# Retrieval of the first tile placed beside the attention of the second, and the second tile's heads split into two groups

## The chip, the cores and the metric

The program runs on the 8 cores of one Trainium2 chip. Every core runs the same instructions on its own 256 of the 2,048 tokens, and nothing is exchanged between cores. The metric is the device time of the slowest core in microseconds (us); lower is better.

## The reference, cut to what matters

Four layers run one after another on `x` (2 sequences, 1024 tokens, 256 channels), each with a residual and a layer norm ahead of it: a causal differential attention (8 heads, two softmaxes each), a gated feed-forward of width 1024, a retrieval, and a gated feed-forward of width 688 whose weights are looked up in a table of 16 values. The retrieval is what the change is about:

```python
Q = layernorm(hidden, g_state, b_state) @ Wq.T
K = (mn @ Wk.T).reshape(N, H, hd).transpose(1, 0, 2)
V = (mn @ Wv.T).reshape(N, H, hd).transpose(1, 0, 2)
xi = Q.reshape(B, S, H, hd).transpose(0, 2, 1, 3)
for _ in range(NUM_STEPS):   # 3
    scores = beta * xi @ K^T          # per head, 256 memory rows
    xi = entmax15(scores) @ V         # softmax-like weights, many of them zero
hidden + concat_heads(xi) @ Wo.T
```

`entmax15` needs a threshold for each row of scores. The kernel finds it by iteration in place of a sort, so each of the 3 steps is a chain of its own: scores, a first threshold, three better ones, weights, and the next state.

## The kernel before, in words

**Tiles and stages.** A core owns two tiles of 128 tokens, called t=0 and t=1 here. A first block of code (`prepare`) makes keys, values and queries of the attention, and keys and values of the retrieval memory. All the rest is `main_stages`: for each tile the attention, feed-forward 0 (`FeedForward`, width 1024), the retrieval (`RetrievalEnds` for its norm and output, `Retrieval` for a group of heads), and feed-forward 1 (width 688). The attention of t=1 sees twice as many keys as that of t=0. Beside these runs `LutWeights`, which looks up the weights of feed-forward 1 in 8 pieces, each a chain of VectorE (bits, L559), ScalarE and GpSimd (leaves, L578 and L571) and VectorE again (picks, L595 and L597). Feed-forward 1 needs all pieces.

**One retrieval step of a group of heads.** For each pair of heads TensorE makes the scores (`pe_scores`, L1053), VectorE takes the 8 largest and from these a start value (`dve_start`, L1062 to L1068), and ScalarE writes the shifted and clipped scores (`act_start`, L1075). Then come evaluations k = 0 to 3: VectorE takes moments of each pair (`dve_moments_of`, L1104), makes sums and a denominator of small vectors, one column for each head (`dve_sums`, `dve_denominator`, L1112 to L1126), while GpSimd makes a numerator and moves the threshold (L1132 to L1145). Between evaluations each head is clipped again at its new threshold, by ScalarE (`act_relus`, L1085) or by VectorE (`dve_relus`, L1095). After the last, TensorE transposes the weights (`pe_turn`, L1154), ScalarE squares them (`act_square`, L1160), TensorE forms the next state four heads at a time (`pe_retrieved`, L1037), and ScalarE copies it out (`act_state`, L1045). The small vectors wait for all heads of the group: a group has one threshold chain. Both tiles have one group of 8 heads. Of its 8 heads ScalarE clips all 8 in evaluations 1 to 3, and 6 in the last clip (`ACT_HEADS`, `ACT_WEIGHTS`).

**The order of the work.** Every engine runs its instructions strictly in program order. That order is written at build time by `engine_orders`, a planner that plays the work through with a cost for each part. Each of its streams (attention, lut, the ends of each tile, each retrieval group) is a fixed sequence on each engine. Of the stream heads that could start within `WINDOW` of the earliest, it takes the one with the longest chain still behind it, plus the stream's `URGENCY`, less `LATE` for each us that it would start later, plus `STAY` if the engine was last on that stream. Nothing of this is left at run time: where an instruction is not ready, all behind it on its engine wait.

**PSUM banks.** The attention uses banks 0 to 4. The retrieval of t=0 uses banks 5, 6, 7, and that of t=1 banks 0 to 3, each group cycling through its banks; `await_bank` waits until the reader of an earlier use has read.

## Time and profile before

| | us |
|---|---|
| three runs | 328.89, 328.97, 347.36 |
| median | 328.97 |
| the profiled execution, device time | 328.56 |
| its span on the slowest core (core 2) | 326.7 |
| spans of the 8 cores | 322.6 to 326.7 |

The span runs from the first to the last instruction of a core; the device time lies 1.9 us above it. TensorE shows 213.2 us busy, VectorE 196.2, ScalarE 184.0 and GpSimd 70.8. Times in the rows are us from the span's start.

### The profile page before, as it was taken

Reading aid. Unit: us, or ns where it says so; the run is one execution under the profiler, and the core shown is the slowest. Engines: PE = TensorE matmul, PEld = TensorE weight load, DVE = VectorE, ACT = ScalarE, POOL = GpSimd, SP = SyncE. Lnnn points to the kernel's source line nnn. Section 1 sums busy time; section 2 is a strip of 40 time slices with the busy share of each in tenths; the row PEclk is TensorE's granted clock in tenths of the full one; section 3 lists DMA queues with packets and bytes.
Section 4 is the critical chain, followed back from the end, with each engine's and each line's share of the span. In section 5 each row is a group of like instructions: output and inputs, shape, how many; then the busy total and the mean of one; then the engine's idle time right before and its main releaser. Section 6 shows DMA issues by size and latency. Waiting matters only on the chain.

```text
span 326.7 us, 4197 instructions; the slowest of 8 cores (322.6 to 326.7 us)
## 1 busy us (share of the span) xinstructions
PE 213.2 (65%) x1390; PEld 180.1 (55%) x1390; DVE 196.2 (60%) x538; ACT 184.0 (56%) x392; POOL 70.8 (22%) x181
## 2 busy tenths in 40 slices
PE   0029578789999999899990008950039900089996
PEld 0028466477877777798890008940039800089984
DVE  1054396583555736767389994499992799941211
ACT  0031443737555464551357999667998579993210
POOL 7313507003305032153200121001230001210000
PEclk9999997979999999999998556995559975579999
DMA  7479970000000000000000000000000000000000
GB/s 174 102 242 302 283 246 2 0 2 2 0 2 0 2 0 3 0 2 0 0 3 0 0 1 0 2 0 0 1 1 2 0 0 1 1 0 2 2 13 20
DMA packets 9206, 11.54 MB, mean 35 GB/s; under 512 B 2096, under 2 KB 7648, under 8 KB 9184
## 3 DMA queue, kind: packets, MB, share of 16 engines
q1 hardware_dynamic: 7648, 10.42, 10.5%
q10 hardware_dynamic: 1536, 0.86, 1.1%
q8 instruction: 11, 0.18, 0.2%
q14 instruction: 11, 0.09, 0.1%
HBM read 11.01 MB, written 0.26 MB: 34 GB/s over the span
## 4 chain that ended last, share of the span: by engine, by line
PE 48%; ACT 16%; DVE 11%; POOL 2%; issue 1%; POOLq 0%
ACT r_over L1085 14%; PE banks L664 12%; PE banks L842 7%; DVE r_stats L1104 7%; PE banks L694 6%; PE banks L1037 5%; PE banks L1154 5%; PE banks L1053 3%; PE banks L865 3%; ACT r_scores L1075 3%; PE banks L937 2%; PE banks L1025 2%; POOL r_rv L911 1%; DVE r_top L1062 1%; PE banks L668 1%
## 5 line engine op out<-in xcount | busy, mean ns | idle before, releaser
L1085 ACT ACTIVATE r_over<-r_scores,r_nt 128x256 f32<-128x256 f32 x180 | 73.5, 495 | 13.8 <-POOL r_nt L1141 13.1
L1154 PE MATMUL banks<-ident,r_over 128*128 128x128 f32 x96 | 16.7, 342 | 76.2 <-ACT r_over L1085 76.2
L1154 PEld LDWEIGHTS banks<-ident,r_over 128*128 128x128 f32 x96 | 14.9, 180 | 78.0 <-issue 77.3
L664 PE MATMUL banks<-qT,kT 128*128 128x256 f32 (+3 forms) x192 | 42.3, 360 | 3.0 <-PEq L77 3.0
L1104 DVE BATCH_NORM_STATS2 r_stats<-r_over 128x6 f32<-128x512 f32 x72 | 44.2, 676 | 0.0
L664 PEld LDWEIGHTS banks<-qT,kT 128*128 128x128 f32 x192 | 31.2, 196 | 10.6 <-issue 6.6
L678 ACT ACTIVATE probs<-banks 128x896 f32<-128x896 f32 (+2 forms) x24 | 19.4, 810 | 27.2 <-PE banks L668 16.8
L1062 DVE MAX8 r_top<-banks 128x8 f32<-128x256 f32 x48 | 18.0, 417 | 17.7 <-PE banks L1053 17.7
L1132 POOL TENSOR_TENSOR r_s_sq<-r_s 128x8 f32<-128x8 f32 x24 | 4.8, 200 | 104.0 <-DVE r_s L1116 104.0
L571 POOL TENSOR_SCALAR lut_leaf<-lut_bit,lut_delta,lut 128x536 f32<-128x536 int32 x32 | 24.9, 793 | 0.0
L1037 PE MATMUL banks<-r_scores,r_V 128*128 128x128 f32 x192 | 22.9, 276 | 0.0
L1075 ACT ACTIVATE r_scores<-banks,r_start 128x256 f32<-128x256 f32 x48 | 18.8, 470 | 7.1 <-DVE r_start L1068 7.1
L1037 PEld LDWEIGHTS banks<-r_scores,r_V 128*128 128x128 f32 x192 | 22.5, 194 | 0.1
L1053 PE MATMUL banks<-r_K,r_xi 128*128 128x256 f32 x96 | 22.4, 379 | 0.0
L597 DVE COPY_PREDICATED lut_leaf<-lut_bit,lut_leaf 128x536 f32<-128x536 int32 x32 | 22.4, 753 | 0.0
L571 POOL TENSOR_SCALAR idx<-lut_bit,lut_delta,lut 128x536 f32<-128x536 int32 x8 | 6.3, 793 | 69.1 <-DVE lut_bit L559 69.1
L694 PE MATMUL banks<-probs,V 128*64 128x256 f32 (+3 forms) x192 | 21.0, 341 | 0.0
L852 ACT ACTIVATE ffn_gate<-banks 128x256 f32<-128x256 f32 (+2 forms) x16 | 5.4, 354 | 26.0 <-PE banks L842 26.0
L578 ACT ACTIVATE lut_leaf<-lut_bit,lut,lut_delta 128x536 f32<-128x536 int32 x24 | 18.6, 823 | 1.0 <-DVE lut_bit L559 1.0
L1053 PEld LDWEIGHTS banks<-r_K,r_xi 128*128 128x128 f32 x96 | 17.5, 190 | 2.0
L597 DVE COPY_PREDICATED idx<-lut_bit,lut_leaf 128x536 f32<-128x536 int32 x24 | 18.0, 748 | 0.0
L1104 DVE BATCH_NORM_STATS2 r_stats<-r_scores 128x6 f32<-128x512 f32 x24 | 15.9, 694 | 0.8 <-ACT r_scores L1075 0.6
(142 smaller groups left out, 389.5 us busy)
## 6 DMA issues: line engine op xcount, KB each, us to landing
x_ctx<-in_x_ctx SPq DMA_DIRECT2D x4, 256.0 KB, 6.9
w_gate<-in_w_gate SPq DMA_DIRECT2D x1, 1024.0 KB, 13.0
w_up<-in_w_up SPq DMA_DIRECT2D x1, 1024.0 KB, 15.8
w_down<-in_w_down SPq DMA_DIRECT2D x1, 1024.0 KB, 18.1
r_wq<-in_Wq SPq DMA_DIRECT2D x1, 1024.0 KB, 20.1
r_wo<-in_Wo SPq DMA_DIRECT2D x1, 1024.0 KB, 17.0
idx<-in_gate_idx SPq DMA_DIRECT2D x1, 688.0 KB, 11.5
idx<-in_up_idx SPq DMA_DIRECT2D x1, 688.0 KB, 13.1
```

The costliest lines, as they stand in the source:

```text
L571: pool.tensor_scalar(self.leaf_of(n, k), self.bit[0][:, :], self.delta[:, k:k + 1], pairs[:, k, 0:1], ALU.mult, ALU.add)\
L597: dve.copy_predicated(self.leaf_of(n, left), self.bit[k][:, :], self.leaf_of(n, left + (1 << k - 1)))\
L664: last = pe.matmul(out, g.kT[:, grp, kt * P:(kt + 1) * P], g.qT[:, grp, row, :, (t + 1) * P - w:(t + 1) * P], start=True, stop=not diagonal)
L694: last = pe.matmul(sums[:, :, P - w:P], g.V[:, kt, self.PAIR * hp + j, :], self.probs[:, number % 2, j, at:at + 2 * w].rearrange("p (s q) ...
L842: last = pe.matmul(self.ps[0:r, self.banks[n % len(self.banks)], (2 * part + j) * P:(2 * part + j + 1) * P], w[:, kc, f * P:f * P + r], se ...
L1037: last = pe.matmul(self.ps[:, self.bank(*use), j * P:(j + 1) * P], self.g.r_V[:, c, h * RD:(h + 1) * RD], self.wT[:, (4 * quad + j) * MC + ...
L1053: last = pe.matmul(self.ps[:, self.bank("scores", s, pair), j * MEM:(j + 1) * MEM], self.xi[:, h, :], self.g.r_K[:, self.heads[h], :], sta ...
L1062: dve.max(out=self.top[:, 2 * pair + j, :], in_=self.ps[:, self.bank("scores", s, pair), j * MEM:(j + 1) * MEM])\
L1075: act.activation(self.S[:, h, :], self.ps[:, self.bank("scores", s, pair), j * MEM:(j + 1) * MEM], ACT.Relu, bias=self.vec["start"][:, h:h ...
L1085: act.activation(self.over[:, h, :], self.S[:, h, :], ACT.Relu, bias=self.vec["nt"][:, h:h + 1]).then_inc(self.act_relu, 1)
L1104: dve.bn_stats(self.stats[:, h:h + 2, :].rearrange("p a b -> p (a b)"), over[:, h:h + 2, :].rearrange("p a b -> p b a")).then_inc(self.sta ...
L1154: last = pe.transpose(self.ps[:, self.bank(*use), (h % 2 * MC + c) * P:(h % 2 * MC + c + 1) * P], self.over[:, h, c * P:(c + 1) * P], self ...
```

## The change

It has three parts.

- The second tile's 8 heads become two groups of 4, each with thresholds, small vectors, semaphores and order of its own. In a group of 4 ScalarE clips 3 heads and VectorE 1 in evaluations 1 to 3, and each 2 in the last clip. Both groups of t=1 take their banks from one list, in the order of their uses in TensorE's program.
- The planner's costs are replaced by others, it keeps track of banks while it plans and not ahead of it, and its urgencies are new: the attention becomes the most patient stream (25.5 becomes -44.8), the table look-up is no longer the last one (-83.4 becomes 3.6), and the streams of both tiles change too. So the orders of all engines are new.
- The output product of the retrieval (`pe_out`) waits for the states of all heads before its first half, where each half had waited for its own four heads.

No operation of the first tile is added or removed; of the second tile's, the small vectors are made per group.

```diff
-HEAD_GROUPS = ((range(0, RH),),) * QT
+HEAD_GROUPS = ((range(0, RH),), (range(0, RH // 2), range(RH // 2, RH)))
 ACT_HEADS = {RH: 8, RH // 2: 3}
 ACT_WEIGHTS = {RH: 6, RH // 2: 2}
...
-GROUP_BANKS = (((5, 6, 7),), ((0, 1, 2, 3),))
+RETRIEVAL_BANKS = ((5, 6, 7), (0, 1, 2, 3))
...
     def pe_out(self, pe, quad):
-        group, of_group = [(group, n) for group in self.groups for n in range(group.QUADS)][quad]
-        pe.wait_ge(group.xi_ready, STEPS * group.QUADS + of_group + 1)
+        if quad == 0:
+            for group in self.groups:
+                pe.wait_ge(group.xi_ready, (STEPS + 1) * group.QUADS)
...
     def bank(self, *use):
-        return self.banks[self.uses.index(use) % len(self.banks)]
+        return self.banks[self.ends.uses.index((self.n, *use)) % len(self.banks)]
...
-COLUMN = 4 / 2400
-LATENCY = 0.15
+N128, N256 = 0.228, 0.455
+LATENCY = 0.12
+SMALL, POOL_SMALL = 0.205, 0.285
+CLIP, EVACUATE, MOMENTS = 0.406, 0.53, 0.615
...
-URGENCY = {"lut": -83.4, 0: 21.7, (0, 0): 19.2, "attention": 25.5, 1: 15.1, (1, 0): 11.1}
-LATE = 7.0
-
-STAY = {"pe": 0.0, "act": 30.0, "dve": 30.0, "pool": 0.0}
+URGENCY = {"lut": 3.6, "attention": -44.8, 0: 0.9, 1: -0.2, (0, 0): 7.5, (1, 0): -4.7, (1, 1): -12.5}
+LATE = 30.0
+
+STAY = {"pe": 0.0, "act": 2.0, "dve": 5.0, "pool": 0.0}
...
+    def needs(engine, what):
+        held = bank_of(what) if engine == "pe" else None
+        if held is None:
+            return after[engine, *what]
+        stage, banks, _ = held
+        return after[engine, *what] + readers.get(stage, [])[-banks:-banks + 1 or None] * (len(readers.get(stage, [])) >= banks)
...
-    for group in ends[0].groups + ends[1].groups:
-        group.uses = [(step[0], *step[3:]) for step in order["pe"] if step[0] in Retrieval.READERS
-                      and group is retrieval[step[1]][step[2]]]
+    for t in range(QT):
+        ends[t].uses = [(step[2], step[0], *step[3:]) for step in order["pe"] if step[0] in Retrieval.READERS and step[1] == t]
```

## Rows read from the trace of the kernel before

**Rows 1.** The page, part 1: busy time, share of the span, instructions
```profile
PE 213.2 (65%) x1390; PEld 180.1 (55%) x1390; DVE 196.2 (60%) x538; ACT 184.0 (56%) x392; POOL 70.8 (22%) x181
```

**Rows 2.** Windows; columns: window, length, busy PE, PEld, DVE, ACT, POOL, clock, DMA
```profile
66.00:98.00 32.00, 31.53 (x238) 24.66 (x238) 18.16 (x41) 17.51 (x26) 6.22 (x8) 0.95 0.01 2
98.00:125.00 27.00, 27.00 (x186) 19.47 (x182) 15.29 (x36) 15.71 (x22) 7.79 (x10) 1.00 0.00 1
125.00:161.00 36.00, 33.38 (x257) 29.96 (x256) 22.04 (x55) 13.96 (x26) 13.16 (x24) 1.00 0.00 1
161.00:289.70 128.70, 52.50 (x337) 48.58 (x336) 103.82 (x301) 105.52 (x254) 18.54 (x90) 0.72 0.00 1
289.70:326.70 37.00, 34.43 (x240) 30.45 (x238) 6.18 (x18) 10.85 (x26) 1.47 (x4) 1.00 0.03 8
```

**Rows 3.** Timeline of single engines in a retrieval step: where TensorE and VectorE idled
```profile
197.27 3.65 PE L1154 MATMUL banks<-ident,r_over 128*128 128x128 f32 x16 [25.55 <-ACT r_over L1085]
206.79 0.76 DVE L1062 MAX8 r_top<-banks 128x8 f32<-128x256 f32 x2 [6.58 <-PE banks L1053]
```

**Rows 4.** Timelines and chain: ends of attention, feed-forward 0 and norm, both tiles
```profile
97.43 0.42 DVE L765 SCALAR_TENSOR_TENSOR X<-banks,X 128x256 f32<-128x256 f32 x1 [1.46 <-PE banks L758]
...
129.23 1.24 PE banks L694 x16
...
136.66 0.42 DVE X L765
...
147.69 1.78 PE banks L842 x16
149.47 0.88 PE banks L865 x4
150.37 0.43 DVE X L873
...
157.17 3.84 PE banks L1025 x32
```

**Rows 5.** Timelines: ScalarE's table load, small vectors, and the first clips of t=0
```profile
133.09 1.28 ACT L852 ACT_TABLE_LOAD   x1
134.38 0.72 ACT L852 ACTIVATE ffn_gate<-banks 128x256 f32<-128x256 f32 x2
...
170.13 0.17 DVE L1112 TENSOR_TENSOR r_mean_sq<-r_stats 128x8 f32<-128x8 f32 x1
...
171.40 3.30 ACT L1085 ACTIVATE r_over<-r_scores,r_nt 128x256 f32<-128x256 f32 x8 [2.35 <-POOL r_nt L1141]
```

**Rows 6.** Groups by line on VectorE: busy us, mean ns, idle before
```profile
L1104 DVE BATCH_NORM_STATS2 r_stats<-r_over 128x6 f32<-128x512 f32 x72 | 44.2, 676 | 0.0
L1062 DVE MAX8 r_top<-banks 128x8 f32<-128x256 f32 x48 | 18.0, 417 | 17.7 <-PE banks L1053 17.7
L1112 DVE TENSOR_TENSOR r_mean_sq<-r_stats 128x8 f32<-128x8 f32 x24 | 4.1, 169 | 0.8
L1126 DVE RECIPROCAL r_rden<-r_den 128x8 f32<-128x8 f32 x24 | 4.9, 203 | 1.0 <-DVE r_den L1122 0.3
L1095 DVE TENSOR_SCALAR r_over<-r_scores,r_nt 128x256 f32<-128x256 f32 x12 | 3.5, 337 | 1.2 <-POOL r_nt L1145 1.2
```

**Rows 7.** Short windows around a fall and a rise of TensorE's clock
```profile
176.00:178.00 2.00, 0.00 (x0) 0.00 (x0) 1.93 (x4) 1.59 (x5) 0.00 (x0) 0.77 0.00 0
...
200.00:202.00 2.00, 2.00 (x16) 2.00 (x15) 0.21 (x1) 1.65 (x4) 0.00 (x0) 0.76 0.00 0
```

**Rows 8.** Chain and timeline: pieces of a step's end and of the program's end
```profile
204.58 1.31 PE banks L1154 x12
...
208.92 1.79 PE banks L1037 x16
...
295.02 3.46 PE banks L937 x16
...
307.98 0.42 DVE L945 TENSOR_TENSOR X<-X,banks 128x256 f32<-128x256 f32 x1 [0.89 <-PE banks L937]
```

More of the change, by code:

```diff
@@ L1181, in attention_parts @@
     cols = lambda t, hp, n: 2 * sum(2 * width(t, kt) for kt in units_of(t)[n])
+    scores = lambda t, hp, n: cols(t, hp, n) * 0.00172 + sum(0.16 if kt >= KPQ * t else 0.06 for kt in units_of(t)[n])
     taken, late = [], []
@@ L1238, in ends_parts @@
     for out, (n, quad) in enumerate(quads):
-        yield "pe", ("out", t, out), 4 * C * COLUMN, [("act", "retrieved", t, n, STEPS - 1, quad)]
+        yield "pe", ("out", t, out), 4 * N256, [("act", "retrieved", t, n, STEPS - 1, quad) for n, quad in quads]
     yield "dve", ("out", t), 0.35, [("pe", "out", t, len(quads) - 1)]
@@ L1246, in retrieval_parts @@
     for quad in range(quads):
[L1247 to L1248 removed]
+        yield "pe", ("queries", *at, quad), 8 * N128, [("act", "norm", t)]
+        yield "act", ("queries", *at, quad), EVACUATE, [("pe", "queries", *at, quad)]
     for s in range(STEPS):
@@ L1288, in lut_parts, with bank_of @@
         if n >= LutWeights.EARLY:
-            yield "dve", ("lut_bits", n), 1.4, []
+            yield "dve", ("lut_bits", n), 1.75, []
             for k in range(half):
                 yield "pool", ("lut_leaf", n, k), 0.8, [("dve", "lut_bits", n)]
-                yield "act", ("lut_leaf", n, half + k), 0.6, [("dve", "lut_bits", n)]
+                yield "act", ("lut_leaf", n, half + k), 0.8, [("dve", "lut_bits", n)]
         for k in range(1, LutWeights.BITS):
-            yield "dve", ("lut_pick", n, k), 0.1 + 0.63 * (LutWeights.LEAVES >> k), \
+            yield "dve", ("lut_pick", n, k), 0.1 + 0.74 * (LutWeights.LEAVES >> k), \
                 [("pool", "lut_leaf", n, half - 1), ("act", "lut_leaf", n, 2 * half - 1)]
-def bank_order(parts):
-    uses = {Attention: [], Retrieval: []}
-    for engine, what, cost, after in parts:
-        for stage, used in uses.items():
-            if engine == "pe" and what[0] in stage.READERS:
-                banks = len(Attention.SLOTS) if stage is Attention else len(GROUP_BANKS[what[1]][what[2]])
-                before = used[-banks:-banks + 1 or None] if len(used) >= banks else []
-                after = after + [(stage.READERS[use[0]], *use) for use in before]
-                used.append(what)
-        yield engine, what, cost, after
+def bank_of(what):
+    if what[0] in Attention.READERS:
+        return "attention", len(Attention.SLOTS), (Attention.READERS[what[0]], *what)
+    if what[0] in Retrieval.READERS:
+        return what[1], len(RETRIEVAL_BANKS[what[1]]), (Retrieval.READERS[what[0]], *what)
+    return None
 def engine_orders():
@@ L1318, in engine_orders @@
     for name, parts in streams.items():
-        for engine, what, time, builds_on in bank_order(parts):
+        for engine, what, time, builds_on in parts:
             part, queue = (engine, *what), queues.setdefault((name, engine), [])
@@ L1343, in engine_orders @@
         for (name, engine), queue in queues.items():
-            part = (engine, *queue[0])
-            if all(before in end for before in after[part]):
+            befores = needs(engine, queue[0])
+            if all(before in end for before in befores):
                 load = TABLE_LOAD if engine == "act" and TABLE.get(queue[0][0], table) != table else 0.0
-                start[name, engine] = load + max([free[engine], *(end[before] + LATENCY * (before[0] != engine) for before in after[part])])
+                start[name, engine] = load + max([free[engine], *(end[before] + LATENCY * (before[0] != engine) for before in befores)])
         first, engine = min((at, engine) for (name, engine), at in start.items())
@@ L1356, in engine_orders @@
             table = TABLE.get(what[0], table)
+        if engine == "pe" and bank_of(what):
+            readers.setdefault(bank_of(what)[0], []).append(bank_of(what)[2])
         order[engine].append(what)
```

64 lines of the change are left out of this document (31 added, 33 removed).

## The prediction

> **What bounds the kernel now.** Start with the busy times [rows 1]. No engine is busy for more than 65% of the span, so the question is which engine or chain ends each stage. The windows by stage answer it [rows 2]. From 66 to 161 TensorE is the bound: it is busy 27.0 of 27 us and 33.4 of 36, while VectorE has 18.2 of 32, 15.3 of 27 and 22.0 of 36. This is the attention of both tiles, then feed-forward 0 of both. From 161 to 289.7 the two retrievals run in step with each other. VectorE (103.8 us) and ScalarE (105.5) are both about 81% busy there, and TensorE 41%. The timeline shows what keeps them from 100% [rows 3]: TensorE stands still for 25.6 us in each of the three steps, then works in one burst of transposes, state products and scores, and VectorE in turn idles 6.6 us at once for the first scores. From 289.7 on, TensorE alone does the end of both tiles: 34.4 us busy of 37.
>
> So the engines are loaded one after another. The change puts the first tile's retrieval, VectorE and ScalarE work, under the second tile's attention, TensorE work, and leaves one tile's ending where there were two. The price is more VectorE work and a later second tile. I make the sum as: when does VectorE's work get going, how much of it is there, how densely does it run, and what follows its last threshold.
>
> **Start of the first tile's retrieval.** The attention alone feeds TensorE up to X of t=0, at 97.85 in both kernels [rows 4]. In the kernel before feed-forward 0 of t=0 then waits until the attention is over; now the attention is the patient one. Feed-forward 0 is 4 times 1.78 + 0.88 = 10.6 us of TensorE [rows 4], with some 3 us of norm ahead, a table load, and gates between: I take 17 us, up to 115. Norm and start of the retrieval take 6.8 us (X at 150.37, queries at 157.17, rows 4), then a quad of queries and the first scores come: the first VectorE work of the retrieval is at about 125, where it was at 162.
>
> **VectorE work from 125 on.** Before: 22.0 + 103.8 + 6.2 = 132.0 us [rows 2]. Added:
> - The second tile makes its small vectors 24 times where it made them 12 times. A set is three operations of 0.17 us and one of 0.20 [rows 6], 0.71 us, though each now has 4 columns and not 8. No row shows 4 columns. The lower bound is half, the upper the row itself. I take the row, because the 8-column operation is so short that columns can hardly be most of it: 12 x 0.71 = 8.5 us (lower end 0: 24 sets at half the time).
> - Clips by VectorE: 10 heads a step (1 x 2 groups x 3 evaluations, and 2 x 2 in the last) in place of 2, so 24 more of 0.337 us [rows 6]: 8.1 us. ScalarE loses these 24 of 0.41 us (8 in 3.30, [rows 5]), 9.9 us.
>
> To be taken off: the part that lies behind the last threshold, half of the 6.2 us of the last window since only one tile ends there now (3.1); and t=0's feed-forward 0 and norm on VectorE, which move ahead of 125 (3.1). Left: 132.0 + 8.5 + 8.1 - 3.1 - 3.1 = 142 us. The moments, the largest item with 0.68 us a pair, and the maxima stay as many.
>
> **How densely it runs.** The kernel before reaches 103.8 / 128.7 = 0.81 in its retrieval stage [rows 2]. The new stage has two parts.
>
> From 125 until the second tile is there only t=0's retrieval, the rest of the look-up and small things run on VectorE. The second tile comes late: TensorE has 32 us of attention left at 98 (to 130.5, rows 4), and before it is done, 10.6 us of feed-forward 0 and some 7 of queries and scores of t=0. At full density that ends near 148. Each first-tile product that cuts in, and each exp that waits behind clips on ScalarE, costs density, so I take 0.85 and 157. X of t=1 comes 6.6 us after its attention ([rows 4]: 130.5 to 137.1), feed-forward 0 takes 17, and the norm 6.8: the second tile's queries start at about 188, where the kernel before has both tiles in their retrieval from about 161 on. One step of a lone group of 8 takes about 33 us: three evaluations of 5.7 (clips 3.3, last moments 0.7, small vectors and thresholds 1.6, of which [rows 5] shows 1.27 for the shorter first one), and 16 for transposes, states, scores, maxima, first moments. With attention and look-up in between I take 38, so t=0 has done 1.6 steps by 188. A tile's step is 103.8 / 6 = 17.3 us of VectorE, so that is 28 us, and with 12 us of look-up and 7 of attention, feed-forward and norm 47 us in 63: density 0.75.
>
> After 188 three chains want VectorE: t=0 and the two groups of t=1. Alone, t=0 would ask for 17.3/33 = 0.52 of it and each group of t=1 for about 11.4 in a chain of 24, 0.47. Together that is more than it has, so density is near 1 until t=0 is through, and perhaps 0.88 for the last one or two steps of the two groups by themselves. I take 0.94 for the remaining 95 us: 101 us, to 289. Over all, 142 us in 164 is a density of 0.87.
>
> **What follows the last threshold.** In the kernel before it is 37 us [rows 2]. For a group of 4 alone: two clips 0.8, transposes of the last pair 0.44 (0.109 each at full clock, rows 8), square 0.6, states of four heads 1.79, copy 0.6, the output product of 8 heads 3.46 [rows 8], and 1.2 for the hops between: 8.9 us. From X after the retrieval of the later tile (307.98, rows 8) to the end of the span, the kernel before takes 18.7 us. It has 4.5 us of waits for the other tile's products in them, so 14.2. Sum 23 us. That `pe_out` now waits for all heads is inside this: all 3.46 us stand behind the last state, where half could have gone before (1.7 us). For t=0 the same edit hides behind other work.
>
> **The sum.** Device time = 125 + 142 / density + 23 + 1.9 (what lies around the span) = 149.9 + 142 / density. At 0.87 it is 313 us. Against the profiled 328.56 that is 15 less, 4.7%; the median of the runs is 0.4 above the profiled one.
>
> **ScalarE** is not the bound by this sum: it has 105.5 us in the retrieval stage before and loses 9.9. It gets more table loads. The trace shows one in the main stages, 1.28 us, with the gate starting 0.01 us after it [rows 5]. Now feed-forward 0 of t=0 cuts into the exps: at least two more loads (2.6 us), and up to eight more (10 us) if exps and gates alternate. Only those ahead of a gate are on the path, some 2 us, inside the 17 taken for feed-forward 0.
> The Trainium skill ("ScalarE: Activation LUTs", "What ACT_TABLE_LOAD costs") gives a further drain of about 1.38 us for each switch and, under "Rules for kernel authors", asks to do all functions of one set before switching, which this change stops doing. The row shows the load without such a drain; by the page two to eight more switches would hold ScalarE 5 to 21 us, by the row 2.6 to 10. Either would delay the exps of the attention most of all.
>
> **The rivals.**
> - *The late second tile eats the gain.* Density stays at the 0.81 of before: 149.9 + 175 = 325 us, no change. For it: the second tile starts some 25 us later, and in 125 to 188 a lone chain cannot fill VectorE. Against it: what held 0.81 were the joint TensorE bursts, and three chains out of step cover these.
> - *Slower: orders fixed at build time, now with more chains in each.* VectorE's list mixes moments, maxima, small vectors and picks of up to four streams. Where the true times depart from the planner's, an instruction that is not ready holds all behind it, three chains at once. Its price: the 24 sets of small vectors of t=1 and the 12 of t=0 are the places, since each ends a chain that others wait for; 0.7 us of stall at each of the 36 is 25 us on top of the 164, a density of 0.75, and a time of 339 us. It decides from 0.765 down. For it: picks of 0.75 us come in runs of up to four ahead of a clip or a moment. Against: the kernel before is ordered in the same way and shows hardly any idle between evaluations (0.0 us before 72 moments, rows 6).
> - *TensorE's clock.* The granted clock fell to half after TensorE stood idle (0.77 in 176 to 178) and came back some 4 us after the burst of 197 had begun [rows 3, 7]. At half clock 16 transposes took 3.65 us (197.27); at full clock 12 took 1.31 [rows 3, 8]. In the second tile's steps TensorE now works in short pieces with gaps, and may stay at 1.2 GHz. Then each group's chain is longer by 1.79 (states) + 0.9 (scores) + 0.4 (transposes) a step, 9 us in three, and the ending by 3.5 (output) and some 3: 15 us, or 328 us. For it: this mean of 0.72 in the stage. Against: where VectorE is the bound, slower chains hide.
> The Trainium skill ("TensorE: Matmul & The Clock Gate", "HAM oscillation — how this bites in real kernels") states that bursts with waits between them start cold each time; the fall and rise of these rows agree, and its rule speaks for this rival.
> - *Better than forecast.* Density 0.95: 299 us. It needs t=0's retrieval to run nearly as fast as alone, and the look-up to fill its gaps.
>
> **How the numbers follow.** About 2% is what a measurement of this kernel can tell from no change: faster is below 322.4 (density above 0.82), slower above 335.6 (below 0.765). Forecast with its own better end: 0.57. Late second tile: 0.22. Clock: 0.07. Stalls in the orders: 0.14. So faster 0.57, same 0.29, slower 0.14. The range goes from the density of 0.95 (299) to that of 0.77 (334), which takes in the two rivals of no change and leaves most of the slow one out. The lower end of the small vectors' cost would take 10 us off VectorE and also lies inside.
>
> **What would show it.** In the profile after: the retrieval's maxima (L1062) first at about 125; t=1's queries at about 188; t=0's output product well before the end; VectorE busy 210 to 214 us in all, and 0.9 or more busy in the stretch where both tiles retrieve; 23 us from the last threshold to the end; 36 clips on VectorE and 156 on ScalarE; three to nine table loads in the main stages. Wrong would be: maxima first after 135, second tile's queries after 200, waits of VectorE for small things all over the late stage, or a clock of 0.5 through the second tile's steps with TensorE on the chain.

## The result, and the profile after

The kernel after takes 335.77 us (median of four executions, 335.47 to 337.45) where the kernel before takes 328.93 beside it: a ratio of 1.023, 95% interval 1.017 to 1.030. Forecast were 313 us and a range up to 334. The change makes the kernel slower by about 2%; the time lies 2 us outside the range. In some executions several cores show a lower granted clock than the rest and a longer span; where that left too few comparable executions of an experiment, I give no ratio and compare single cores whose clock is near that of the kernel before, which says less than a ratio does.

The profiled execution took 337.45 us, its span (core 7) is 335.4. The busy times, on the page of the kernel after:

```profile
PE 234.2 (70%) x1390; PEld 193.8 (58%) x1390; DVE 211.9 (63%) x610; ACT 180.0 (54%) x372; POOL 83.6 (25%) x226
```

VectorE's 211.9 us are inside the 210 to 214 that the forecast gave, so the amount of work was right [rows 1]. The windows by stage say where it is spread (columns: the stretch, its length, busy time of TensorE, its weight loads, VectorE, ScalarE and GpSimd, granted clock, DMA share):

```profile
66.00:98.00 32.00, 30.14 (x217) 23.70 (x218) 18.20 (x41) 17.59 (x27) 6.19 (x8) 0.89 0.01 2
...
125.00:161.00 36.00, 28.67 (x205) 22.01 (x204) 28.23 (x75) 26.29 (x55) 8.37 (x19) 0.97 0.00 1
161.00:188.00 27.00, 20.32 (x110) 18.39 (x109) 16.45 (x48) 16.55 (x35) 5.96 (x13) 0.72 0.00 1
188.00:220.00 32.00, 23.72 (x150) 21.15 (x150) 24.34 (x74) 21.37 (x51) 7.25 (x27) 0.89 0.00 1
220.00:250.00 30.00, 16.35 (x72) 13.55 (x71) 24.24 (x82) 18.48 (x45) 5.18 (x24) 0.77 0.00 1
250.00:280.00 30.00, 9.56 (x47) 8.09 (x48) 26.40 (x83) 20.24 (x49) 8.48 (x39) 0.60 0.00 1
280.00:307.20 27.20, 19.23 (x122) 17.12 (x121) 20.28 (x67) 17.09 (x40) 7.06 (x32) 0.91 0.00 1
307.20:335.40 28.20, 24.37 (x152) 20.41 (x150) 5.45 (x16) 5.25 (x14) 0.78 (x3) 0.96 0.03 10
```

Beside [rows 2]: VectorE now has 28.2 us of work in 125 to 161 where it had 22.0, and the ending is 28 us long in place of 37. Both are what the change was to bring. But in between no window reaches a density of 0.9: 16.5 of 27, 24.3 of 32, 24.2 of 30, 26.4 of 30. A narrower cut at the second tile's last query product shows the two parts of the forecast:

```profile
125.00:200.25 75.25, 56.12 (x356) 46.37 (x354) 53.36 (x141) 50.49 (x108) 17.16 (x43) 0.86 0.00 1
200.25:307.20 106.95, 61.73 (x342) 53.94 (x343) 86.58 (x283) 69.53 (x162) 25.14 (x111) 0.79 0.00 1
205.40:307.20 101.80, 56.59 (x313) 48.79 (x312) 83.52 (x274) 67.23 (x157) 23.39 (x107) 0.79 0.00 1
```

From 125 to the last threshold VectorE works 53.4 + 86.6 = 139.9 us (forecast: 142) in 182.2, a density of 0.77 (forecast: 0.87). Up to the second tile's queries it is 0.71, and with both tiles' retrievals under way 0.81 to 0.82 (forecast: 0.94).

The second of these stretches has two parts itself. The first tile's last threshold comes at 274.8, and from there on only the two groups of t=1 are left:

```profile
205.40:274.80 69.40, 33.72 (x171) 28.50 (x169) 59.99 (x196) 45.78 (x108) 16.32 (x75) 0.73 0.00 1
274.80:307.20 32.40, 22.86 (x142) 20.29 (x143) 23.53 (x78) 21.45 (x50) 7.07 (x33) 0.92 0.00 1
```

With three chains VectorE is 0.86 busy (forecast: near 1), with the two groups by themselves 0.73 (forecast: perhaps 0.88).

How little the overlap did shows best over the whole stretch from X of t=0 to the last threshold, first in the kernel before and then in the kernel after:

```profile
97.85:289.05 191.20, 112.38 (x775) 97.47 (x772) 140.66 (x389) 134.80 (x300) 39.49 (x124) 0.81 0.00 1
100.33:307.25 206.92, 142.01 (x866) 120.00 (x863) 155.29 (x462) 136.93 (x292) 53.00 (x171) 0.84 0.00 1
```

The stretch grew by 15.7 us and VectorE's work in it by 14.6. Its density was 0.74 and is 0.75, so what was added came on top, and the shorter ending gave back 9 us of it.

The timeline of the stretch in which t=1's attention ends (start, duration, engine, line; in brackets the idle time ahead and what ended it):

```profile
156.96 0.55 PE L694 MATMUL banks<-probs,V 128*64 128x128 f32 x8 [2.80 <-ACT probs L678]
...
160.48 3.65 PE L1154 MATMUL banks<-ident,r_over 128*128 128x128 f32 x16 [1.77 <-ACT r_over L1085]
160.66 0.35 DVE L731 SCALAR_TENSOR_TENSOR y_tok<-y_maps,neg_lambda 128x128 f32<-128x128 f32 x1
...
163.92 4.71 PE L1037 MATMUL banks<-r_scores,r_V 128*128 128x128 f32 x32
...
168.47 2.76 PE L1053 MATMUL banks<-r_K,r_xi 128*128 128x256 f32 x12
...
169.54 0.76 DVE L1062 MAX8 r_top<-banks 128x8 f32<-128x256 f32 x2 [7.14 <-PE banks L1053]
...
171.07 0.38 PE L740 MATMUL banks<-ident,y_tok 128*128 128x128 f32 x2
...
177.22 0.37 DVE L765 SCALAR_TENSOR_TENSOR X<-banks,X 128x256 f32<-128x256 f32 x1
```

`y_tok` is ready at 161.0, but its two transposes (L740) stand behind t=0's transposes, states and scores in TensorE's order, and start at 171.07; X of t=1 comes 20 us after the last attention product where it came 6.6 after it [rows 4]. In the same place VectorE is without work for 7.14 us. The queries of t=1 then start here, forecast for 188:

```profile
200.25 5.38 PE L1025 MATMUL banks<-r_hid_T,r_wq 128*128 128x128 f32 x32 [0.90 <-ACT r_hid_T L929]
```

What VectorE waited for from 205.4 to 307.2 (the view of waits: total us, times, the longest):

```profile
DVE r_top L1062 <- PE banks L1053: 9.1, 4, 2.8
DVE r_stats L1104 <- ACT r_over L1085: 3.6, 2, 2.7
DVE r_over L1095 <- POOL r_nt L1141: 0.6, 2, 0.5
DVE r_stats L1104 <- ACT r_scores L1075: 0.5, 1, 0.5
DVE r_over L1095 <- POOL r_nt L1145: 0.4, 1, 0.4
```

Half of its idle 18.3 us (101.8 less 83.5) is still the wait for first scores that [rows 6] show for the kernel before (17.7 us there, in three steps of two tiles in step). Three chains did not cover it. And the groups by line that answer to [rows 6] and to the costs of the clock:

```profile
L1104 DVE BATCH_NORM_STATS2 r_stats<-r_over 128x6 f32<-128x512 f32 x72 | 47.2, 691 | 7.6 <-ACT r_over L1085 6.5
L1095 DVE TENSOR_SCALAR r_over<-r_scores,r_nt 128x256 f32<-128x256 f32 x36 | 11.4, 337 | 2.8 <-POOL r_nt L1145 2.1 <-POOL r_nt L1141 0.6
L1112 DVE TENSOR_TENSOR r_mean_sq<-r_stats 128x4 f32<-128x4 f32 (+1 forms) x36 | 6.0, 166 | 1.2
L1085 ACT ACTIVATE r_over<-r_scores,r_nt 128x256 f32<-128x256 f32 x156 | 66.3, 498 | 25.2 <-POOL r_nt L1145 20.1 <-POOL r_nt L1141 5.0
L1037 PE MATMUL banks<-r_scores,r_V 128*128 128x128 f32 x192 | 31.0, 332 | 8.2 <-ACT r_scores L1160 8.2
```

Moments waited 0.0 us before and wait 7.6 now. A state product takes 332 ns in the mean where it took 276.

So, by dates, the 24.3 us between the forecast's span (313 less 1.9) and the real one are: 12 us by which the second tile's queries are late, 7 by which the stretch from there to the last threshold is longer (107.0 for 100, as 125 + 142/0.87 is 288), and 5 in the ending (28.2 for 23). In the forecast's own terms, with the measured work at its two densities, they are: 4 us for 0.71 in place of 0.75 up to the second tile's queries (75.3 for 71), 15 for 0.81 in place of 0.94 behind them (107.0 for 92), and the same 5.

### The profile page after: what moved, and what is told of

Same layout as the page of the kernel before. It is cut to its first block, busy times and chain, and to the rows that moved or that the text cites. A ratio compares the mean times of both kernels' runs of the same rounds, so it can differ in the third digit from the quotient of the medians.

```text
span 335.4 us, 4359 instructions; the slowest of 8 cores (328.3 to 335.4 us)
## 1 busy us (share of the span) xinstructions
PE 234.2 (70%) x1390; PEld 193.8 (58%) x1390; DVE 211.9 (63%) x610; ACT 180.0 (54%) x372; POOL 83.6 (25%) x226
## 4 chain that ended last, share of the span: by engine, by line
PE 39%; DVE 20%; ACT 10%; POOL 5%; issue 5%; POOLq 0%
PE banks L842 9%; PE banks L664 8%; DVE r_stats L1104 8%; ACT r_over L1085 7%; PE banks L1037 6%; DVE r_top L1062 4%; PE banks L865 3%; PE banks L694 3%; PE banks L1025 3%; PE banks L1154 2%; PE banks L1053 2%; POOL r_rv L911 2%; ACT r_scores L1160 1%; DVE r_bound L1065 1%; DVE r_s L1116 1%
## 5 line engine op out<-in xcount | busy, mean ns | idle before, releaser
L1085 ACT ACTIVATE r_over<-r_scores,r_nt 128x256 f32<-128x256 f32 x156 | 66.3, 498 | 25.2 <-POOL r_nt L1145 20.1
L1104 DVE BATCH_NORM_STATS2 r_stats<-r_over 128x6 f32<-128x512 f32 x72 | 47.2, 691 | 7.6 <-ACT r_over L1085 6.5
L664 PE MATMUL banks<-qT,kT 128*128 128x256 f32 (+3 forms) x192 | 43.8, 369 | 4.2 <-PEq L77 3.0
L1154 PE MATMUL banks<-ident,r_over 128*128 128x128 f32 x96 | 16.5, 325 | 32.7 <-ACT r_over L1085 26.6
L1132 POOL TENSOR_TENSOR r_s_sq<-r_s 128x4 f32<-128x4 f32 (+1 forms) x36 | 7.2, 199 | 122.1 <-DVE r_s L1116 122.1
L1037 PE MATMUL banks<-r_scores,r_V 128*128 128x128 f32 x192 | 31.0, 332 | 8.2 <-ACT r_scores L1160 8.2
L1037 PEld LDWEIGHTS banks<-r_scores,r_V 128*128 128x128 f32 x192 | 29.4, 242 | 10.2 <-issue 7.6
L1154 PEld LDWEIGHTS banks<-ident,r_over 128*128 128x128 f32 x96 | 13.2, 167 | 35.7 <-issue 35.1
L1053 PE MATMUL banks<-r_K,r_xi 128*128 128x256 f32 x96 | 23.7, 391 | 3.0 <-ACT r_xi L1045 2.6
L1045 ACT ACTIVATE r_xi<-banks 128x512 f32<-128x512 f32 x16 | 9.4, 597 | 16.6 <-PE banks L1037 15.5
L694 PEld LDWEIGHTS banks<-probs,V 128*64 128x64 f32 x192 | 11.2, 137 | 10.1 <-ACT probs L678 4.6
## 6 DMA issues: line engine op xcount, KB each, us to landing
r_wq<-in_Wq SPq DMA_DIRECT2D x1, 1024.0 KB, 18.5
```

The source lines that it names most:

```text
L664: last = pe.matmul(out, g.kT[:, grp, kt * P:(kt + 1) * P], g.qT[:, grp, row, :, (t + 1) * P - w:(t + 1) * P], start=True, stop=not diagonal)
L694: last = pe.matmul(sums[:, :, P - w:P], g.V[:, kt, self.PAIR * hp + j, :], self.probs[:, number % 2, j, at:at + 2 * w].rearrange("p (s q) ...
L1037: last = pe.matmul(self.ps[:, self.bank(*use), j * P:(j + 1) * P], self.g.r_V[:, c, h * RD:(h + 1) * RD], self.wT[:, (4 * quad + j) * MC + ...
L1053: last = pe.matmul(self.ps[:, self.bank("scores", s, pair), j * MEM:(j + 1) * MEM], self.xi[:, h, :], self.g.r_K[:, self.heads[h], :], sta ...
L1085: act.activation(self.over[:, h, :], self.S[:, h, :], ACT.Relu, bias=self.vec["nt"][:, h:h + 1]).then_inc(self.act_relu, 1)
L1104: dve.bn_stats(self.stats[:, h:h + 2, :].rearrange("p a b -> p (a b)"), over[:, h:h + 2, :].rearrange("p a b -> p b a")).then_inc(self.sta ...
```

## The experiments

The theories are: the late second tile sets the end (A in the expectations); TensorE's clock does, with stalls (B); VectorE's load, to which the groups added, does (C); the fixed orders, misjudged by the planner's prices, do (D).

**The second tile earlier (e1).** The last parts of the attention go ahead of everything else:

```diff
-        ... way[engine, *queues[key][0]] + URGENCY.get(key[0], 0.0) - LATE * ...
+        ... way[engine, *queues[key][0]] + urgency(key[0], queues[key][0]) - LATE * ...
+def urgency(stream, what):
+    return HURRY if what[0] in ("attn_turn", "attn_yT", "attn_out") else URGENCY.get(stream, 0.0)
```

> Edit: in the planner the closing parts of the attention (turn, yT, output) get urgency +100 in place of -44.8; all else as in the changed kernel. Theory A (the late second tile is what costs): X of t=1 is ready about 7 us after the last attention product, not 20 us after it, the second tile's queries start near 190 and not 200, and all that follows moves with them: 326 to 329 us. Theory B (the dense part after 200 is slow by itself, through TensorE's clock and stalls): the earlier start only makes the three chains share VectorE for longer, the first tile ends later, and the time stays at 333 to 338 us.

Measured: 338.11 us, ratio 1.028 (1.022 to 1.033), no better than the kernel after. The edit did its work: on core 0, X of t=1 comes at 159.2 where it comes at 172.0 in the kernel after, and its last query product starts at 191.8 for 199.9. But the stretch from there to the last threshold grew by more (core 0):

```profile
191.80:303.80 112.00, 56.74 (x313) 49.27 (x313) 90.33 (x292) 75.29 (x177) 25.32 (x117) 0.75 0.00 1
```

VectorE had 90.3 us left there in place of 83.5, at nearly the same density (0.81 for 0.82), and the stretch takes 112.0 us for 101.8. Theory A falls for this edit: what is gained at the start is lost, most of it as VectorE's work that has not been done by then. It is not cleared for every order; the table below comes back to it.

**The clock held up (e2, e9, e10, e12).** From the second tile's queries on, TensorE makes four idle products of the identity with itself behind each threshold, into columns that nobody reads:

```diff
+                elif what == "warm":
+                    group = retrieval[n][at[0]]
+                    pe.wait_ge(ends[1].hid_ready, KC)
+                    pe.wait_ge(group.nt_ready, at[1] * EVALS + at[2] + 1)
+                    for _ in range(WARM):
+                        pe.matmul(ps[:, 4, 256:384], g.ident[:, :], g.ident[:, :], start=True, stop=True)
```

> Edit: after each new threshold, from the second tile's queries to its output product, TensorE also makes 4 idle products of the identity into an unused part of bank 4 (0.9 us at full clock); all orders are those of the changed kernel. Theory B, clock: the granted clock in 200 to 312 rises from about 0.78 towards 1.0, L1037 falls from 332 ns a product to about 280, and the time falls by 5 to 10 us, to 326 to 331. Rival: TensorE is off the path there, or the idle products stand in the way of real ones: clock up or not, the time stays within 2 us of the changed kernel or rises.

Measured: 331.82 us, ratio 1.010 (1.003 to 1.017), 4 us less than the kernel after; the spans of all cores are 326.8 us in the mean, for 330.3. The windows and the states' group show that the clock is what changed:

```profile
220.00:250.00 30.00, 19.08 (x130) 16.75 (x131) 26.17 (x89) 20.98 (x49) 5.66 (x28) 0.97 0.01 1
250.00:280.00 30.00, 22.95 (x151) 20.49 (x151) 25.48 (x77) 21.95 (x51) 7.50 (x35) 0.86 0.00 1
```

```profile
L1038 PE MATMUL banks<-r_scores,r_V 128*128 128x128 f32 x192 | 24.5, 284 | 3.7 <-ACT r_scores L1161 3.7
```

The granted clock is 0.97 and 0.86 where it was 0.77 and 0.60, and a state product takes 284 ns for 332. The same edit on top of e1:

> Edit: both the closing parts of the attention at urgency +100 and the 4 idle products after each threshold from the second tile's queries on. If the earlier second tile of the first experiment was worth something that the clock took back (0.872 there against 0.886), it shows now: 322 to 328 us, below the 331.8 of the idle products alone. If the start of the second tile does not set the end, 331 to 336 us.

Measured: 334.6 us, ratio 1.017 (1.010 to 1.024). So the early second tile is worth nothing with the clock held, either. On the order of before with one group (e4, below):

> Edit: the idle products in the kernel with one group and the urgencies of before (326.6 us without them). Here TensorE's work comes in three long bursts, and only the first some 4 us of each run at half clock, so the theory that scattered TensorE work is what makes the clock dear in the changed kernel expects little: 323 to 327 us, a gain of 0 to 3. If any kernel with retrieval stages gains the same 4 us or more from a held clock, the clock does not tell the two orders apart: 319 to 323 us.

Measured: 327.95 us, ratio 0.998 (0.994 to 1.002), beside 0.988 for e4 without them. In the order of before they gave nothing back. They did little to the clock there: in the retrievals it is 0.72 with them and 0.67 without, so this run does not price it. With ten products in place of four:

> Edit: 10 idle products after each threshold in place of 4, in the changed kernel. If 4 already hold the clock, more only stands in the way: 2.2 us at each of some 30 places, 333 to 345 us. If the clock still fell between them (0.77 to 0.89 in two stretches), it now stays at full: 327 to 331.

Measured: 357.9 us, ratio 1.089 (1.082 to 1.096): 22 us more than the kernel after, and above what was expected. The idle products then stand in the way of the real ones.

**Groups and urgencies (e3, e4, e6).** One edit gives the second tile one group; another puts the planner's urgencies back to those of the kernel before and keeps its new costs.

```diff
-HEAD_GROUPS = ((range(0, RH),), (range(0, RH // 2), range(RH // 2, RH)))
+HEAD_GROUPS = ((range(0, RH),),) * QT
```

```diff
-URGENCY = {"lut": 3.6, "attention": -44.8, 0: 0.9, 1: -0.2, (0, 0): 7.5, (1, 0): -4.7, (1, 1): -12.5}
-LATE = 30.0
-STAY = {"pe": 0.0, "act": 2.0, "dve": 5.0, "pool": 0.0}
+URGENCY = {"lut": -83.4, 0: 21.7, (0, 0): 19.2, "attention": 25.5, 1: 15.1, (1, 0): 11.1, (1, 1): 11.1}
+LATE = 7.0
+STAY = {"pe": 0.0, "act": 30.0, "dve": 30.0, "pool": 0.0}
```

> Edit: both tiles have one group of 8 heads; the planner, its costs and its urgencies are those of the changed kernel. This is the overlap without the groups. Theory A: the first tile's steps and the second tile's start stay as in the changed kernel, VectorE has 16 us less to do, but when the second tile is alone it has one chain of 33 us a step: 335 to 345 us. Rival (the extra VectorE work of the groups costs more than their overlap gives): 322 to 330 us.

Measured: 333.63 us, ratio 1.013 (1.006 to 1.020), in neither of the two ranges. It is 2 us below the kernel after, and the intervals of the two ratios overlap.

> Edit: one group of 8 heads for each tile, and urgencies, LATE and STAY of the kernel before; costs, bank tracking and the wait of the output product as changed. Both theories: attention first, then both retrievals in step, 327 to 332 us, the time of the kernel before. Rival: the new costs or the wait for all heads cost something by themselves: above 333 us.

Measured: 326.57 us, ratio 0.988 (0.983 to 0.993). This is the order of before with the change's new prices and without its groups and its early first tile, and it is 1.2% faster than the kernel before.

> Edit: the second tile in two groups as in the changed kernel, but urgencies, LATE and STAY of the kernel before. With the other three this fills the table of groups by order. If the groups are what costs, this is above the one-group run with the same urgencies (326.6) by 8 to 15 us, since 16 us of VectorE work come on top in a stage that VectorE fills. If the order is what costs, it is within 4 us of 326.6.

Measured: the lowest two of four are 346.1 and 346.9 us, with spans of 339 to 344 in the first; the others are above 358. That is some 20 us above e4, and more than was expected. Between the kernel after and e3 it is 2.

Neither pair prices the groups alone, because the planner writes another order when there are two groups. X of t=1 comes 63 us behind X of t=0 in e6 and 39 in e4, and 77 in the kernel after and 64 in e3. What the pairs do show is that no gain of the groups is to be seen. With one group the change's urgencies, which place the first tile's retrieval early, cost 7 us (e3 against e4) where the forecast had a gain.

**Less work for VectorE (e5, e7).** ScalarE clips all heads of the second tile's groups:

```diff
-ACT_HEADS = {RH: 8, RH // 2: 3}
-ACT_WEIGHTS = {RH: 6, RH // 2: 2}
+ACT_HEADS = {RH: 8, RH // 2: 4}
+ACT_WEIGHTS = {RH: 6, RH // 2: 4}
```

> Edit: in a group of 4 ScalarE clips all 4 heads (it was 3, and 2 in the last clip), VectorE none. Theory C (VectorE's own clips cost more than their 0.34 us, since the moments after one start only 0.47 us after it): VectorE has 10 us less to do than the changed kernel and the time falls by 5 to 10 us, to 326 to 331. Theory B (the clock and TensorE's chains alone): ScalarE's clips get longer by one head a round, the chain of a group with them, and the time stays within 3 us of 335.8.

Measured: 336.21 us, ratio 1.018 (1.010 to 1.026), as the kernel after. But most cores were granted a clock of 0.82 to 0.83 here, where the kernel after has 0.88, so the time alone does not decide. The parts (core 0 of the run, at 0.85):

```profile
198.60:298.00 99.40, 64.19 (x318) 55.56 (x318) 77.38 (x246) 78.43 (x185) 21.48 (x107) 0.68 0.00 1
298.00:330.70 32.70, 28.27 (x147) 23.34 (x146) 4.92 (x14) 6.08 (x16) 0.77 (x3) 0.77 0.03 9
```

VectorE has 6.1 us less in the joint stretch, the stretch is 2.4 us shorter, and the ending is 4.5 us longer, at a clock of 0.77 in place of 0.96. In two executions core 0 kept a mean clock of 0.884, and its spans are 324.1 and 324.2, where core 0 of the kernel after has 326.7 to 332.2. These two readings say that VectorE's clips may cost some 5 us. With the idle products as well:

> Edit: both, the clips of groups of 4 all on ScalarE and the 4 idle products after each threshold from the second tile's queries on. If the clock and VectorE's clips are two separate costs, their gains add: the gain of the idle products (4 us) and that of the clips, 322 to 328 us. If they are one slack seen twice, no better than the better of the two.

Measured: 338.72 us, with some cores at 0.79 to 0.88. The others, at 0.92 to 0.95, have spans of 320 to 329 us, 323.9 in the mean; e2 has 321 to 332 and 326.8, and the kernel after 330.3. The stretch from the last query product of t=1 to the last threshold, in e7 (core 1) and then in e2 (core 0):

```profile
202.20:297.30 95.10, 78.49 (x543) 72.36 (x543) 77.98 (x247) 78.34 (x186) 21.51 (x107) 0.93 0.00 1
```

```profile
202.90:302.00 99.10, 76.56 (x535) 69.52 (x534) 83.90 (x275) 67.98 (x158) 23.26 (x107) 0.95 0.00 1
```

At nearly the same clock, 5.9 us less of VectorE's work made it 4.0 us shorter. So Theory C explains 3 to 5 us, and on these cores the gains of the clips and of the clock add: 6 us together, which brings them to the 324.5 that the cores of the kernel before have in the mean.

**The planner's prices and one place in the order (e13, e14).**

```diff
-            yield "pe", ("scores", *at, s, pair), 2 * N256, [states]
+            yield "pe", ("scores", *at, s, pair), (2 * N256 * (1 + t)), [states]
-                yield "dve", ("relus", *at, s, k, pair), 0.28 * min(2, 2 * pair + 2 - act_heads), [threshold]
+                yield "dve", ("relus", *at, s, k, pair), 0.28 * min(2, 2 * pair + 2 - act_heads) + 0.35, [threshold]
...
```

> The kernel after with its planner told two things that its own trace shows: a clip on VectorE keeps the values from being read for 0.35 us more (the 0.47 us between a clip and the moments that read it), and the second tile's queries, scores and states cost TensorE double, as at the lower level of the clock. All fixed orders are written anew from these prices; nothing is computed otherwise. Theory D (misjudged prices put ScalarE and VectorE in orders in which a ready clip stands behind a copy that waits for TensorE, and that is most of the 15 us between 200 and 307 us): 322 to 327 us. Rival (three chains of thresholds, each as long as its own steps, set the end in any order that keeps two groups): 332 to 338 us.

Measured: 351.5 us beside 346.7 for the kernel before, two times that do not compare with those above. The two cores at 0.876 and 0.896 of the profiled execution have spans of 330.8 and 327.4; the kernel after has 328.3 to 335.4 at 0.876 to 0.887. From t=0's first query product to the last threshold they take 177.5 and 176.3 us, for 179.5. That is the rival's case with 2 or 3 us for Theory D, if anything.

The trace after has a place that looks like D at its plainest, on ScalarE:

```profile
298.82 0.57 ACT L1160 ACTIVATE r_scores<-banks 128x512 f32<-128x512 f32 x1
303.01 0.60 ACT L1045 ACTIVATE r_xi<-banks 128x512 f32<-128x512 f32 x1 [3.62 <-PE banks L1037]
303.50 1.29 ACT L1085 ACTIVATE r_over<-r_scores,r_nt 128x256 f32<-128x256 f32 x3
```

The three clips have had their threshold since 301.37 (GpSimd's L1145 at 301.17, 0.20 long) and stand behind a copy that waits for TensorE. The edit moves such copies behind the other group's clips:

```diff
+    acts = order["act"]
+    for i in range(len(acts) - 1, -1, -1):
+        if acts[i][0] == "retrieved" and acts[i][1] == 1:
+            j = i + 1
+            while acts[j][0] == "relus" and acts[j][1] == 1 and acts[j][2] != acts[i][2]:
+                j += 1
+            acts.insert(j - 1, acts.pop(i))
```

> The kernel after with one change in ScalarE's order alone: each copy of the second tile's new states goes behind the clips of the other group that directly follow it, so that the wait of 3.62 us at 303.0 us of the trace after, in which three ready clips stood, goes. Theory D: 3 to 6 us less than the kernel after (330 to 333 us), as these places recur in each step. Rival (the copy's own group is as late, so what the one group gains the other loses): 334 to 338 us.

Measured: 350.8 us beside the same 346.7; the cores at 0.880 and 0.882 of the profiled execution have spans of 327.9 and 331.9, and 177.6 to 178.0 us from first query to last threshold, 1.5 to 2 us less than the kernel after. ScalarE's waits from 205 on, first in the kernel after (to 307), then in e14 (core 6, to 303):

```profile
ACT r_xi L1045 <- PE banks L1037: 12.9, 4, 3.7
ACT r_over L1085 <- POOL r_nt L1145: 10.9, 11, 1.9
...
ACT r_over L1085 <- POOL r_nt L1141: 1.1, 2, 0.6
```

```profile
ACT r_over L1085 <- POOL r_nt L1145: 14.1, 12, 2.0
...
ACT r_over L1085 <- POOL r_nt L1141: 4.4, 3, 3.3
ACT r_xi L1045 <- PE banks L1037: 2.1, 4, 0.7
```

The wait for the states fell from 12.9 to 2.1 us, and the waits for thresholds rose from 12.0 to 18.5. The visible stall is gone, and most of it has become another. Theory D falls as the main cause, for these prices and this place; that another order is much better is what the next runs show.

**Another order (e8, e11, e15, e16).** A third set of urgencies, with e1's priority for the attention's last parts and one group:

```diff
+URGENCY = {'lut': -158.3, 0: 26.4, (0, 0): 27.1, 'attention': -0.5, 1: 2.9, (1, 0): -1.0}
+LATE = 60.0
+HURRY = 88.4
+STAY = {"pe": 0.0, "act": 0.0, "dve": 2.0, "pool": 0.0}
```

> Edit: one group of 8 heads for each tile, and other urgencies (lut -158.3, attention -0.5, t=0 26.4 and 27.1, t=1 2.9 and -1.0, closing parts of the attention 88.4, LATE 60, STAY 0 and 2): feed-forward 0 of t=0 and its norm come before the second tile's attention is done, so the two retrievals run some 30 us apart instead of 8, and neither is beside the attention for long. Theory: the gain is in keeping the two retrievals half a step apart, with TensorE's burst of one under VectorE's work of the other, without extra VectorE work: 315 to 324 us. Rival: any order with a clock at half and chains out of step loses what it gains: 326 to 333 us.

Measured: 334.74 us (322.74 to 335.94) beside 330.46, with cores at 0.82 to 0.85 in each execution. The others, at 0.886 to 0.923, have spans of 310 to 316 us, in four executions all four cores of a die; the kernel before has 320 to 330 at 0.87 to 0.88.

> The eight heads of the second tile in one group, the new prices and bank tracking, and the third set of urgencies, run again in more rounds, since its undisturbed cores had spans of 310 to 316 us. If those spans are its own: 313 to 321 us and a ratio near 0.96 to the kernel before. If the disturbance belongs to this order: 328 to 335 us again, ratio 1.00 to 1.02.

Measured: 335.52 us, beside 346.7 for the kernel before. Again cores at 0.78 to 0.86 set the times, and the cores at about 0.90 have 310 to 317 us. The first case of this expectation holds for these spans, the second for the times. So this order gains some 11 us over the kernel before on cores that kept their clock, but in no execution did all eight keep it. With the four idle products:

> Edit: the idle products in the one-group kernel with the other urgencies (its cores with a clock of 0.89 to 0.91 had spans of 310 to 315 us). With a held clock in the second tile's steps all cores should come to 308 to 314 and the run to 312 to 318 us, unless cores are still held down by something that idle products do not lift, as in its slow runs: then 325 to 335.

Measured: 324.44 us, ratio 0.990 (0.981 to 0.998), in neither range. All cores of the profiled execution are at 0.894 to 0.904, with spans of 319.7 to 321.6. That is some 7 us above the cores of e8 and e15 at about the same clock, so the idle products cost something here. And with two groups:

> The third set of urgencies (that of e8, e11 and e15, whose undisturbed cores had spans of 310 to 318 us with one group) with the second tile's heads in two groups as in the kernel after, the second group with the urgency of the first. The second tile's queries come some 30 us earlier than in the kernel after. If the two groups cost as much here as in the order of before (some 20 us between e4 and e6): spans of 330 to 338 us on undisturbed cores. If they cost as little as in the order of the kernel after (2 us between e3 and after): 312 to 320 us. If a second chain helps once both tiles are in step: below 310 us.

Measured: 342.44 us, ratio 1.041 (1.035 to 1.047), spans of 335 to 340. Here too the urgencies give another order when there are two groups (X of t=1 comes 65 us behind that of t=0, and 51 in e15; the queries come 8 us earlier than in the kernel after, not 30), so this is no measure of the groups alone either. Its VectorE waited 17.4 us at only four places for first scores in the joint stretch, as its two groups ran in step with each other.

**One number over all of them.** The stretch from the last query product of t=1 to the last threshold, and VectorE's work in it (windows of one core, at a mean clock of 0.86 to 0.90, of 0.85 in e5 and e6 and 0.94 in e2):

| kernel | us | VectorE busy | density |
|---|---|---|---|
| after | 101.8 | 83.5 | 0.82 |
| e1 earlier second tile | 112.0 | 90.3 | 0.81 |
| e2 four idle products | 99.1 | 83.9 | 0.85 |
| e3 one group | 111.5 | 86.0 | 0.77 |
| e4 one group, order of before | 118.0 | 97.4 | 0.83 |
| e5 clips on ScalarE | 99.4 | 77.4 | 0.78 |
| e6 two groups, order of before | 116.9 | 93.2 | 0.80 |
| e13 other prices | 100.1 | 84.2 | 0.84 |
| e14 clips first | 100.5 | 83.7 | 0.83 |
| e15 one group, third order | 111.9 | 89.8 | 0.80 |
| e16 two groups, third order | 114.5 | 85.2 | 0.74 |

The kernel before has 0.81 [rows 2]. Two chains or three, in step or apart: no order came above 0.84, and with the idle products it was 0.85.

The table also shows what an order can gain. e3 and e15 have the same heads in the same groups, and equally long stretches. What sets their cores 15 us apart (329 and 314 in the mean) is what lies around the stretch: the last query product of t=1 comes 78 us behind X of t=0 in e15 and 89 in e3, and the ending takes 28.6 us in place of 32.9. So in e1 an earlier second tile gained nothing, but between these two orders it came with most of the gain.

## Why the prediction was wrong

- **What bounds the kernel before** was read rightly, and so was **the amount of work**: 139.9 us of VectorE for 142, 36 clips on it and 156 on ScalarE. The chosen value for the small vectors held: on 4 columns L1112 takes 0.16 to 0.17 us, as on 8.
- **The start** at 125 was 132.1. Of the 7 us, 2.5 are this core's own (X of t=0 at 100.33 for 97.85), 2.4 are feed-forward 0 (19.4 us for 17), and the rest is norm and first scores. The second tile's queries came at 200 and not at 188. The step "X of t=1 comes 6.6 us after its attention" missed: it took 20, since that duration was read in a stage where no other tile's products stood in TensorE's order. In e1 and e9, where 8 us of this lateness are gone, the time is no better, so by itself it is a miss of a date and not shown as the cause; e15 beside e3 says that in another order it can count.
- **The step that failed is the density.** Up to the second tile's queries the forecast of 0.75 was near (0.71). "I take 0.94 for the remaining 95 us" is the term: 0.81 was measured from the queries on and 0.82 from the last of them, and the table shows 0.74 to 0.85. The 86.6 us of work would have taken 92 us at 0.94 and took 107: 15 of the 24 us. Both halves of the term were too high, 0.86 for "near 1" and 0.73 for "perhaps 0.88". The argument was that three chains together ask for more of VectorE than it has, each 0.47 to 0.52 of it, reckoned from a lone chain's length. In company the chains grew longer. The third step of t=0 took 72 us where its second took 43 (its last thresholds are at 159.4, 202.3 and 274.8). The second and third step of t=1's later group took 41 and 34 (232.1, 273.2, 307.25), where 24 were reckoned, and all but the start of that third one ran without t=0. That each chain also waits at ScalarE and TensorE, whose orders it shares, fits the waits above, but no run shows it as the cause.
- **The late second tile** (325 us by a density of 0.81 over all, for 0.77 measured) has its 0.81 in the joint stretch, but e1 does not bear out its mechanism. **Stalls in the fixed orders** (339 us, deciding below 0.765) came nearest in density, 0.77 over all. Its priced mechanism, 0.7 us at each of 36 small vector sets, is not what happened: VectorE's waits for clips, first shifted scores and thresholds are 5 us in the joint stretch, and 9 are the first scores that this forecast held to be covered. What e14 took away at such a place came back at another.
- **TensorE's clock** was real at 4 us (e2) of the 15 priced. The states' term was 1.79 us in each of six group-steps, 10.7 us of TensorE's time; the group L1037 grew by 8.1 us (31.0 for 22.9). From 250 to 280 TensorE worked 9.6 of 30 us, in pieces with waits between them, at a granted clock of 0.60, most of it at the lower level. This agrees with the rule of the Trainium skill that was cited ("TensorE: Matmul & The Clock Gate", "HAM oscillation — how this bites in real kernels"), by which such bursts start cold each time.
- **The ending** was 28.2 us for 23. From the last threshold to t=1's X (L946, 320.24) it took 13.0 for 8.9: t=0's feed-forward 1 is still on TensorE there (L842 and L865 ahead of L1154, L1037 and L938 of t=1). The early first tile was not early enough to be out of the way.
- **The table loads** came as forecast (six in the main stages) and cost what the row says. This timeline shows loads at 108.23 and 113.18 with the gate right behind:

```profile
108.23 1.28 ACT L852 ACT_TABLE_LOAD   x1
109.53 0.66 ACT L852 ACTIVATE ffn_gate<-banks 128x256 f32<-128x256 f32 x2
...
113.18 1.28 ACT L852 ACT_TABLE_LOAD   x1
114.47 0.38 ACT L852 ACTIVATE ffn_gate<-banks 128x256 f32<-128x256 f32 x1
```

The Trainium skill ("ScalarE: Activation LUTs", "What ACT_TABLE_LOAD costs") adds a drain of about 1.38 us to each switch. The gates start 0.02 and 0.01 us after the load's end here, so the row decided rightly.

**What stays open.** About 4 us of the loss are the clock and 3 to 5 VectorE's clips. The planner's new prices and bank tracking with one group cost nothing (e4), and the new urgencies cost 7 us on top of that. The groups alone are not priced. Why the joint stretch stops at about 0.8 in every order is not settled. That chains share three engines and a wait removed becomes another is an argument; e14 shows it at one place. A shorter chain at the same work on all engines, which would prove it, was not tried.

## What to carry to other kernels

Overlapping dependent chains did not fill the engine that all of them want here. Read the density of an existing joint stretch and take it for the new one, unless something that holds it down is removed by name: 0.81 was in the trace, and 0.94 was an argument. Before a visible stall is taken out, ask what the instructions behind it wait for next. And an order that a planner makes is worth varying by itself: with the same work and one group, three sets of urgencies gave spans of about 329 (e3), 320 (e4) and 313 us (e8, its undisturbed cores). When an experiment changes what the planner is given, look whether the order stayed the same before the difference is put down to the edit.

## What was not expected of the hardware

- Four idle products of 128 columns behind each threshold held the granted clock at 0.97 and 0.86 where it had been 0.77 and 0.60, and gave 4 us in one order (e2) and nothing in another (e10); with ten of them the kernel took 22 us more than the kernel after (e12).
- The granted clock can be below its full level while TensorE works without a pause: in e5 the last feed-forward block of 48 products (L842) took 8.42 us on core 5 at a granted clock of 0.69, where it takes 6.03 in the kernel after. What lowered it is not shown.
- Small vector operations of 4 columns take about as long as those of 8 (L1112: 164 ns for 169), so two groups of 4 pay nearly twice for their small vectors.
